# Shared-expert half products inside the routing loop, and the output turn of an attention tile moved ahead of a probability turn

**Profile.** The page is one execution under the profiler, slowest core; times in us unless marked ns, Lnnn a source line. Parts: engine busy times, 40 slices in busy tenths (PEclk is TensorE's granted clock), DMA queues, the critical chain, the costliest instruction groups (busy, mean ns, idle before and its releaser), DMA issues. The chain is left out here.

```text
span 794.7 us, 15141 instructions
## 1 busy us (share of the span) xinstructions
PE 671.0 (84%) x4162; PEld 451.0 (57%) x4163; DVE 562.8 (71%) x1180; ACT 375.9 (47%) x828; POOL 329.1 (41%) x642
## 2 busy tenths in 40 slices
PE   5999999979999799988998878999998668916665
PEld 4677777744444485466776656766776423304444
DVE  5888888855999873234223888888888556459995
ACT  3566666650000021244231446556556446679993
POOL 2123222244767343401113552233332368658883
PEclk9999999998999857999999899999999879966667
DMA  8905000001232000264531130000000000000011
GB/s 306 386 2 181 1 0 0 1 1 24 51 45 52 14 0 34 86 201 134 147 108 59 54 106 2 1 1 0 0 0 2 0 2 0 0 0 2 0 53 53
DMA packets 27336, 41.92 MB, mean 53 GB/s; under 512 B 3520, under 2 KB 22608, under 8 KB 26400
## 3 DMA queue, kind: packets, MB, share of 16 engines
q1 hardware_dynamic: 23808, 31.14, 13.0%
q0 software_dynamic: 3488, 10.28, 3.6%
HBM read 31.15 MB, written 10.26 MB: 52 GB/s over the span
## 5 line engine op out<-in xcount | busy, mean ns | idle before, releaser
L216 POOL TENSOR_TENSOR var_eps<-mv,powers 128x1 f32<-128x1 f32 x96 | 19.1, 199 | 221.9 <-DVE mv L211 221.0
L301 PE MATMUL ps<-ident,work 128*128 128x128 f32 x512 | 78.7, 276 | 19.1 <-ACT wide L433 19.0
L654 PE MATMUL ps<-ctxT,small 128*128 128x512 f32 x192 | 85.0, 603 | 1.5 <-ACT xnT_all L630 0.8
L433 ACT COPY wide<-ps 128x512 f32<-128x512 f32 x128 | 75.5, 590 | 22.1 <-PE ps L301 22.0
L500 DVE TENSOR_REDUCE work<-ps 128x8 f32<-128x1024 f32 x64 | 78.0, 1218 | 6.7 <-PE ps L294 5.6
L503 DVE TENSOR_TENSOR work<-ps,work 128x1024 f32<-128x1024 f32 x64 | 78.4, 1225 | 5.3
L294 PE MATMUL ps<-wide,work 64*128 64x512 f32 x256 | 73.2, 648 | 8.5 <-DVE work L503 7.9
L301 PEld LDWEIGHTS ps<-ident,work 128*128 128x128 f32 x512 | 58.6, 141 | 34.7 <-issue 18.4
L428 ACT ACTIVATE work<-work 128x1024 f32<-128x1024 f32 x64 | 68.3, 1067 | 10.6 <-DVE work L503 10.3
L693 POOL TENSOR_TENSOR ctxT<-xn_all 128x1024 f32 (+1 forms) x32 | 59.9, 1893 | 25.8 <-PE ps L654 25.8
L654 PEld LDWEIGHTS ps<-ctxT,small 128*128 128x128 f32 x192 | 36.8, 193 | 47.4 <-issue 44.9
(11 more groups left out here) (191 smaller groups left out, 1531.3 us busy)
## 6 DMA issues: line engine op xcount, KB each, us to landing
wide<-in_expert_gu SPq DMA_DIRECT2D x1, 4096.0 KB, 21.0
small<-hank SPq DMA_DIRECT2D x32, 128.0 KB, 3.8
sorted_x<-small POOLq DMA_DIRECT2D x1, 2944.0 KB, 10.5
work<-sorted_x SPq DMA_DIRECT2D x23, 128.0 KB, 2.0
sorted_y<-work POOLq DMA_DIRECT2D x23, 128.0 KB, 2.4
xn_all<-in_ctx_rev_t SPq DMA_DIRECT2D x1, 2048.0 KB, 10.9
wide<-in_expert_d SPq DMA_DIRECT2D x1, 2048.0 KB, 25.2
xn_all<-in_ffn_w SPq DMA_DIRECT2D x2, 1024.0 KB, 6.2
```

The costliest lines, as they stand in the source:

```text
L301: mm = pe.transpose(T[:, h * P:(h + 1) * P], prob[r][:, h * P:(h + 1) * P], ident)
L433: act.copy(probT[r], T).then_inc(s["pT"], 1)
L654: mm = pe.matmul(ps[4 * u + o], toep[u][:, c, lt * P:(lt + 1) * P], kv[u][:, c, half * 512:(half + 1) * 512], start=(c == 1 - lt), stop=(c ...
```

**Starting point.**

| what | before |
|---|---|
| device time, median of 3 runs | 795.08 us (794.5 to 797.13) |
| time of the profiled execution; its span | 796.4 us; 794.7 us |
| PE busy | 671.0 us, 84% |
| DVE busy | 562.8 us, 71% |
| ACT busy | 375.9 us, 47% |
| POOL busy | 329.1 us, 41% |

**Computes.**

```python
x = x + attn0(layernorm(x), w_qkv, b_qkv, w_o, b_o)      # 16 heads of 16, 128 queries and keys a tile
x = x + long_conv(ctx, ctx, layernorm(x), ...)
x = x + moe(layernorm(x), ...)
x = x + attn1(layernorm(x), Wq, bq, Wk, bk, Wv, bv)      # same heads, no output projection
x = x + memory_attention(layernorm(x), ctx, mask)
x = x + bitlinear_ffn(layernorm(x), ...)

def moe(h):                                              # h: 2048 x 256, 8 experts, top 1
    logits = h @ router_w.T
    val, idx = top_k(logits, 1)
    out = 0
    for e in range(8):
        out += where(idx == e, sigmoid(val), 0) * ((silu(h @ w1[e]) * (h @ v1[e])) @ w2[e])
    return out + (silu(h @ shared_gate.T) * (h @ shared_up.T)) @ shared_down.T
```

**Change tried.** In both attention layers PE turns tile t-1's output ahead of the output projection and of the second quarter of tile t's probabilities, where it stood behind both; ACT copies oT ahead of the values of tile t+1. In routing, PE issues one half product of the shared gate and up behind each tile from the seventh on (13 halves, that is six pieces and a half), and the other half of the seventh piece behind the loop; the remaining nine pieces follow the ranks. ACT's and DVE's share of six of these pieces stands in their routing streams, which are now unrolled; ACT makes the gate's exponential before the remaining pieces instead of behind them.

```diff
--- before.py
+++ after.py
@@ -401,14 +401,14 @@
                         wait(pe, s["attT"], 2 * (t - 1))
                     follow("pe", pe, t, u, "X read")
                     front_transpose(pe, f, t + 2, u, X)
+                if there(t - 1):
+                    pe_o_turn(pe, t - 1)
                 if layer == 0 and there(t - 2):
                     if isinstance(t, int) and t == 2:
                         pe.wait_ge(w_o_loaded, 16)
                     pe_out(pe, t - 2)
                 if there(t):
                     pe_turn(pe, t, u, 1)
-                if there(t - 1):
-                    pe_o_turn(pe, t - 1)
                 follow("pe", pe, t, u, 3, X=X, KO=M)
 
             def tensor(pe):
@@ -470,10 +470,10 @@
                     act_exp(act, t, 0)
                 if layer == 0 and there(t - 2):
                     act_attT(act, t - 2)
+                if there(t - 1):
+                    act_oT(act, t - 1)
                 if there(t + 1):
                     act_v(act, t + 1, 1 - u)
-                if there(t - 1):
-                    act_oT(act, t - 1)
                 if there(t):
                     act_copy(act, t, 0)
                 if there(t + 2):
@@ -888,16 +888,29 @@
 
 
             DOWN_FIRST = 8
+            def pe_half(pe, n, p, kt):
+                c, k = p // 2, p % 2
+                if kt == 0:
+                    pe.wait_ge([s["sh_silu"], s["sh_h"]][k], 2 * n + c + 1)
+                    if p == 0:
+                        pe.wait_ge(f.xnT, f.base_T + 4 * n + 4)
+                mm = pe.matmul(ps[4 + p], w_sh_gu[:, kt, k * D + c * P:k * D + (c + 1) * P],
+                               xnT_all3[:, kt, ds(n * 512, 512)],
+                               start=(kt == 0), stop=(kt == KT - 1), skip_group_check=True)
+                if kt == KT - 1:
+                    mm.then_inc(s[f"sh_{'gu'[k]}{c}"], 1)
+
             def pe_piece(pe, n, p):
-                c, k = p // 2, p % 2
-                pe.wait_ge([s["sh_silu"], s["sh_h"]][k], 2 * n + c + 1)
-                if p == 0:
-                    pe.wait_ge(f.xnT, f.base_T + 4 * n + 4)
                 for kt in range(KT):
-                    mm = pe.matmul(ps[4 + p], w_sh_gu[:, kt, k * D + c * P:k * D + (c + 1) * P],
-                                   xnT_all3[:, kt, ds(n * 512, 512)],
-                                   start=(kt == 0), stop=(kt == KT - 1))
-                mm.then_inc(s[f"sh_{'gu'[k]}{c}"], 1)
+                    pe_half(pe, n, p, kt)
+
+
+            IN_ROUTING = 7
+
+            def piece_at(t):
+
+                q = (t - 8) // 2
+                return divmod(q, 4) if t % 2 == 0 and 0 <= q < IN_ROUTING else None
 
             def act_piece(act, n, p):
                 if p % 2 == 0:
@@ -914,18 +927,17 @@
                     dve.tensor_tensor(sh_h[:, ds(n * 1024 + c * 512, 512)], sh_silu[c], ps[4 + p],
                                       ALU.mult).then_inc(s["sh_h"], 1)
 
-            def routing(eng, body):
-
-                for t in range(4):
+            def routing(eng, body, piece):
+
+                for t in range(NB + 3):
                     body(eng, t, t % 2, t // 2)
-                with eng.Fori(2, 7) as i:
-                    for u in range(2):
-                        body(eng, 2 * i + u, u, i)
-                for t in range(14, NB + 3):
-                    body(eng, t, t % 2, t // 2)
+                    if piece_at(t):
+                        piece(eng, *piece_at(t))
 
             def pieces(eng, piece):
-                with eng.Fori(1, 4) as n:
+
+                piece(eng, 1, 3)
+                with eng.Fori(2, 4) as n:
                     for p in range(4):
                         piece(eng, n, p)
 
@@ -1100,10 +1112,11 @@
                 pe.wait_ge(moe_loaded, 64)
                 for t in range(NB + 3):
                     pe_route(pe, t, t % 2, t // 2)
-                pe_piece(pe, 0, 0)
+                    if t >= 6:
+                        q, kt = divmod(t - 6, 2)
+                        pe_half(pe, q // 4, q % 4, kt)
+                pe_half(pe, 1, 2, 1)
                 pe_positions(pe)
-                for p in range(1, 4):
-                    pe_piece(pe, 0, p)
                 pieces(pe, pe_piece)
                 pe_shared(pe, 0, DOWN_FIRST)
                 pe.wait_ge(s["expert"], 1)
@@ -1117,12 +1130,11 @@
             def scalar(act):
                 act.wait_ge(conv_done, 2 + 2 * CH)
                 act.copy(tick_act, powers[:, 1:2]).then_inc(s["sh_silu"], 2)
-                routing(act, act_route)
-                for p in range(4):
-                    act_piece(act, 0, p)
-                pieces(act, act_piece)
+                routing(act, act_route, act_piece)
+                act_piece(act, 1, 2)
                 act.wait_ge(s["rank"], 1)
                 act.activation(gate_e, mx, ACT.Exp, scale=-1.0).then_inc(s["gate_exp"], 1)
+                pieces(act, act_piece)
                 act_turn(act, 0, 0)
                 slots("act", act, act_slot, 1, 1)
 
@@ -1133,10 +1145,8 @@
                 dve.memset(ones_bf, 1.0).then_inc(bf_ready, 1)
                 dve.memset(tick, 0.0).then_inc(s["sh_h"], 2)
                 dve.engine_nop().then_inc(s["x_shared"], 2)
-                routing(dve, dve_route)
+                routing(dve, dve_route, dve_piece)
                 dve_positions(dve)
-                for p in range(4):
-                    dve_piece(dve, 0, p)
                 pieces(dve, dve_piece)
                 dve_gate(dve)
                 dve_shared(dve, 0, DOWN_FIRST)
```

**Forecast.** PE was taken to set the pace in attention, waiting for ACT's copy, and to run routing at half clock. About 14 us from attention plus 5 net from routing made 19 us, so 776 us, range 766 to 789.

**Outcome.** Run time went down by 2.5%.

The kernel takes 776.68 us (median of 4 runs, 774.09 to 778.23) where it took 796.11 us beside it; the ratio is 0.9754 with a 95% interval of 0.9717 to 0.9791, that is 19.6 us less (16.6 to 22.5). The span of the profiled execution is 772.3 us; that execution is the fastest of the four, so differences between the traces add up to 22.4 us.

The account below looks back on a forecast made before the run.

Parts of the forecast that it names:

- The attention mechanism: Attention: ACT copies oT while otherwise waiting for values, PE fills the gap with the output turn; about 14 us together.
- the routing term: Routing: halves lengthen it by some 5 us, 2 us return, at most 9 us won at the slots; net about 5 us.
- Layer 1 was sized: Attention layer 1: most of PE's 0.88 us wait a tile, times 16 tiles, 14 us, should go.
- Layer 0 was sized: Attention layer 0: it waits little, so about 1 us is gained.
- the mechanism: Routing: thirteen halves make PE denser, so the full clock is granted after a few tiles.
- its two sizes: Routing: growth of some 5 us with 2 us returned at the ranks; at most 9 us won at the slots.
- the limit set on the slots' start: Routing to slots: sorted rows can only be asked for at the scatter's end; less loading, at most 9 us won.
- the scatter's delay by routing: Ahead of the scatter: routing grows by some 5 us, of which 2 us return at the ranks; forecast at 3 us.

**Why the prediction was right, and which of its terms were off.**

The prediction said 776 us: some 13 us from attention layer 1, where PE stood before its second probability turn until ACT had copied the first quarter, 1 us from layer 0, and 5 us net from routing. Measured were 776.68 us. The attention mechanism was right and carries most of the gain. That the sum came out within 1 us is in part luck: in the traces layer 1 gave 10.5 us, the stretch up to routing 5.7 and routing 4.2, so that one term was too high and one too low, and inside the routing term two errors cancelled.

**Main cause: the attention order.** With the two attention moves alone the kernel was 18.0 us faster (ratio 0.9774, 0.9731 to 0.9818); with the routing part alone 5.7 us (0.9928, 0.9901 to 0.9954). PE's idle time ahead of the probability turns, put down to ACT's copy, fell from 19.0 to 6.0 us, and in layer 1 from 15.6 to 3.6. Over four tiles in the middle of layer 1 (us, then busy time and instructions of PE, its weight loads, DVE, ACT and POOL, granted clock, DMA share, GB/s), first before and then after:

```profile
511.72:555.01 43.29, 40.00 (x365) 29.77 (x364) 37.84 (x84) 26.07 (x61) 13.70 (x36) 1.00 0.00 1
...
518.27:558.36 40.09, 40.01 (x366) 29.78 (x365) 37.59 (x85) 27.29 (x61) 13.66 (x36) 1.00 0.00 0
```

PE's work is the same; its 3.29 us of idle time, 0.82 us a tile, are gone. ACT's move is needed beside PE's: with PE's new order but ACT's old one a tile of layer 1 took 10.4 us, between the 10.8 of before and the 10.0 of the whole change, since ACT then sits 2.04 us waiting for the values while oT is ready, and PE's output turn waits behind it. ACT's move without PE's was not run.

**Layer 1 was sized a little too high.** Forecast were some 13 us, from 0.88 us a tile. In the middle of the loop a tile took 10.0 us instead of 10.8, 0.8 us less; from the first slot to the end of layer 1 the trace shows 10.5 us less.

**Layer 0 was sized too low: 1 us forecast, 5.7 us measured** up to the first turn of routing, by the traces before and after and also with attention alone. In the middle of this layer PE had no gap to close (40.05 us busy of 40.05 in four tiles before); the tile in the loop went from 10.0 to 9.9 us, and the last reciprocal of the layer came 2.6 us earlier (175.8 to 173.2). The other 3 us lie behind that, in the drain, where the last tiles are finished and the convolution begins; there the granted clock differs. Two windows of the trace before:

```profile
178.00:182.00 4.00, 3.28 (x8) 2.02 (x9) 0.91 (x4) 0.63 (x2) 0.68 (x2) 0.51 0.00 0
182.00:186.00 4.00, 4.00 (x9) 1.87 (x8) 0.93 (x5) 0.37 (x1) 0.74 (x2) 0.63 0.00 0
```

and the same two of the trace after:

```profile
178.00:182.00 4.00, 4.00 (x13) 1.80 (x12) 1.15 (x6) 0.37 (x1) 0.74 (x2) 1.00 0.00 0
182.00:186.00 4.00, 3.23 (x10) 1.49 (x9) 1.73 (x2) 0.37 (x1) 2.83 (x2) 1.00 0.23 42
```

The third number from the right is the clock: PE fell to half speed while it drained layer 0 before, and did not after. In the three traces with PE's old order it fell (0.51, 0.50 and 0.77 from 178 to 182); of the five with the new order four kept 1.00 throughout the drain and one, that with the scatter held back, fell to 0.76 and 0.81 for two windows. From the last reciprocal to the convolution's first sum on DVE the two traces that fell to 0.5 took 13.9 us, the two that fell to between 0.76 and 0.81, one of either order, 12.7, and the four that kept 1.00 11.0. So these 3 us go with the clock and not with the order as such. In these traces the fall is rarer with the new order; that the order brings this about, and not where the drain happens to lie, is not shown, since no run moved the drain alone.

**Routing: the mechanism was right, its two sizes were not.** The prediction let thirteen half products lengthen routing by 5 us, with 2 us returned at the ranks, let the slots win at most 9 us, which would leave 6 where it counted 5, and expected the full clock to be granted after a few of the halves. One window of the trace before and three of the trace after:

```profile
280.00:284.00 4.00, 3.82 (x19) 3.42 (x20) 3.14 (x15) 0.99 (x3) 1.75 (x5) 0.50 0.00 0
...
272.00:276.00 4.00, 4.00 (x22) 3.56 (x20) 3.19 (x17) 1.12 (x3) 1.63 (x4) 0.50 0.00 0
276.00:280.00 4.00, 4.00 (x13) 2.34 (x13) 1.74 (x9) 0.37 (x1) 1.12 (x4) 0.65 0.00 0
280.00:284.00 4.00, 4.00 (x27) 2.94 (x25) 2.73 (x13) 2.52 (x4) 1.90 (x5) 1.00 0.00 0
```

The first half is issued at 275.9, and from 280 on the clock is 1.00 (2.4 GHz) where it was 0.50 (1.2 GHz) all through routing before, with PE busy for 3.82 of 4.00 us there with transposes and logits. The Trainium skill (TensorE: Matmul & The Clock Gate, Part 1: The HAM clock gate) puts it as "the default state is throttled, and activity releases the throttle"; these windows agree in that the clock rises behind the added products, though the share of time that the profile calls PE busy hardly changed. The two transposes of a tile's sum then take 0.38 us instead of 0.67 and its logits 0.51 instead of 0.86, and routing grew from 30.8 to 32.6 us from its first turn to its last logits, 1.8 us and not 5. The ranks gave these back: from there to the finished positions it took 5.6 us instead of 7.5. So the scatter started no later. With the thirteen halves added and no piece taken away, the kernel took 1.3 us more (ratio 1.0016, 0.9992 to 1.0041): in routing the clock pays for nearly all of their 11 us.

With the first rows asked for at 325.92 and some 2 us for their loading, the slots could have started 9 us earlier, counted from the start of routing (62.8 us behind it instead of 72.2; an estimate from these rows). They started 4.2 us earlier. The prediction let the first slot follow the loading of the sorted rows; in fact it waited for the shared down products, whose adds on DVE came late. The timeline after:

```profile
318.06 0.42 DVE L958 TENSOR_TENSOR x<-x,ps 128x256 f32 x1
...
318.63 1.10 PE L950 MATMUL ps<-w_sh,work 128*128 128x256 f32 x4 [0.20 <-DVE x L958]
...
321.44 0.42 DVE L958 TENSOR_TENSOR x<-x,ps 128x256 f32 x1 [2.95 <-remote]
321.97 0.73 PEld L950 LDWEIGHTS ps<-w_sh,work 128*128 128x128 f32 x4 [2.64 <-issue]
...
326.36 0.42 DVE L958 TENSOR_TENSOR x<-x,ps 128x256 f32 x1 [4.50 <-remote]
```

DVE takes up at 326.36 the product that PE began at 318.63 and was through with 1.10 us later, and PE waits for DVE in turn. "remote" means that the profile has no instruction of about that time to put the semaphore's step down to. The trace's record of the semaphore itself has the steps for the adds at 321.44 and 326.36 at 321.30 and 326.23: DVE starts 0.13 us behind each, so it is the step that comes late and not DVE. Unrolling DVE's loop left 8.0 us of standing in place; holding the scatter back until the adds were done took it away (no wait above 0.87 us, eight adds in 7.2 us, in one trace). So these signals come late while the scatter runs, and of the 9 us that routing could have won 4 are left. The step that failed is the limit set on the slots' start, hidden in the sum because the scatter's delay by routing, forecast at 3 us, did not come about either.

**What to carry to other kernels.**

When an in-order engine waits for a copy, look at what the copying engine itself stands waiting for just before: putting the copy that is ready ahead of the one that is not, and giving the waiting engine its next independent work to fill the rest, took 0.8 us out of every tile of layer 1, where the second move alone took 0.4. Look in each place for the gap first: in layer 0, where PE had none, the second move alone made the tile 0.4 us longer. Products moved into a stage that PE passes at half clock can be nearly free, if they bring it to the full clock; a run that adds them without taking anything away tells how much they cost. Before counting on an earlier start of the next stage, check every chain that ends there, and not only the longest one of before.

**What the runs showed of the hardware beyond that.**

While an indirect scatter of sixteen tiles runs on GpSimd's queue, semaphore steps from PE to DVE arrive more than 6 us late near its end (in the whole change an add started at 326.36 whose product was through at 319.73): 8.2 us of waits put down to "remote" between DVE's adds in the whole change, 8.2 us with routing alone, none with the scatter held back. All seven traces in which the scatter runs beside these products have such waits. In the kernel before, DVE and ACT show the same (6.2 us ahead of a multiplication and 7.4 us ahead of a SiLU of the shared expert), where PE went on with its products without a pause. The other way round nothing is late: DVE's add of 321.44 ended at 321.86, and PE's next weight load follows at 321.97. By which path the scatter holds these signals up, and whether it is the product's last write or its signal that hangs, is left open, as the ends of products are modelled.
